# Softmax sums, reciprocals and weights on GpSimd instead of VectorE, in a one-core vision tower with a product-key expert layer

## The diff under test

The function `weights` moves from VectorE's program into GpSimd's, right behind each `exps_step`. There the sum of eight is three additions of halves (two of them in the used-up `exps_in`), the scale 2^15 is put into the sum, the reciprocal is a power with exponent -1, and the two copies of the weights are one product of 128 elements. VectorE's signal that places are ready (`s_ab`) and GpSimd's that weights are ready (`s_pk`) are now two, and TensorE waits for both. GpSimd waits, before it writes weights, until TensorE has turned those of two tiles before (`s_v`); VectorE waits, before it writes new scores, until GpSimd has read the old ones (`s_em`).

```diff
--- before.py
+++ after.py
@@ -103,6 +103,7 @@
 
         ident = sb("ident", [P, P])
         row_exp = sb("row_exp", [P, PICKS])
+        neg_one = sb("neg_one", [P, HEADS])
         neg_half = sb("neg_half", [P, PH])
 
 
@@ -383,7 +384,8 @@
         s_ex = sem("scores_ready")
         s_em = sem("exponents_ready")
         s_e = sem("exps_ready")
-        s_pk = sem("picks_ready")
+        s_ab = sem("pick_places_ready")
+        s_pk = sem("pick_weights_ready")
         s_v = sem("picks_turned")
         s_tv = sem("turned_in_sbuf")
         s_vf = sem("turned_free")
@@ -506,6 +508,7 @@
                                base=0, pattern=[[-1, P]], channel_multiplier=1).then_inc(s_const, 1)
             pool.memset(exps[:, :], 1.0)
             pool.memset(row_exp[:, :], float(np.exp(1.0))).then_inc(s_const, 1)
+            pool.memset(neg_one[:, :], -1.0)
             pool.memset(neg_half[:, :], -0.5).then_inc(s_const, 1)
             pool.iota(iota8[:, :], pattern=[[1, TOPK]], base=0, channel_multiplier=0,
                       allow_small_or_imprecise_dtypes=True).then_inc(s_const, 1)
@@ -574,6 +577,8 @@
             pool.wait_ge(s_b, 4)
             pool.tensor_tensor(q_scale[:, :], q_vare[:, :], neg_half[:, :], ALU.pow).then_inc(s_bpool, 1)
 
+            chain[0] += HALVES * BPH
+
             def exps_step(T):
                 pool.wait_ge(s_ex, T + 1)
                 later = score[:, :, 1:TOPK]
@@ -585,6 +590,24 @@
                                    row_exp[:, 0:HEADS * (TOPK - 1)].rearrange("p (h k) -> p h k", h=HEADS), e_in,
                                    ALU.pow).then_inc(s_e, 1)
 
+            def weights(T, r):
+
+                e3 = exps[:, :].rearrange("p (h k) -> p h k", h=HEADS)
+                pool.wait_ge(s_e, T + 1)
+                if T > 1:
+                    pool.wait_ge(s_v, T - 1)
+                by_4 = exps_in[:, 0:HEADS * 4].rearrange("p (h k) -> p h k", h=HEADS)
+                by_2 = exps_in[:, HEADS * 4:HEADS * 6].rearrange("p (h k) -> p h k", h=HEADS)
+                link(pool.tensor_tensor(by_4, e3[:, :, 0:4], e3[:, :, 4:8], ALU.add))
+                link(pool.tensor_tensor(by_2, by_4[:, :, 0:2], by_4[:, :, 2:4], ALU.add))
+                link(pool.tensor_tensor(norm_z[:, :], by_2[:, :, 0], by_2[:, :, 1], ALU.add))
+                link(pool.tensor_scalar(norm_z[:, :], norm_z[:, :], 1.0 / W_SCALE, None, ALU.mult))
+                link(pool.tensor_tensor(inv_z[:, :], norm_z[:, :], neg_one[:, :], ALU.pow))
+                pool.tensor_tensor(picks[:, r, 2, :, :].rearrange("p m (h k) -> p m h k", h=HEADS),
+                                   e3.unsqueeze(1).to_broadcast([P, 2, HEADS, TOPK]),
+                                   inv_z[:, :].unsqueeze(1).unsqueeze(3).to_broadcast([P, 2, HEADS, TOPK]),
+                                   ALU.mult).then_inc(s_pk, 1)
+
             def split_features(i, parts, par):
 
                 pool.wait_ge(s_fhi, i + 1)
@@ -603,14 +626,17 @@
             def block_rests(i, par):
                 product_rests(i, par, 0)
                 exps_step(2 * i + 2)
+                weights(2 * i + 2, 0)
                 product_rests(i, par, 1)
                 if i + 2 < NBLK:
                     split_features(i + 2, feat_parts[par], par)
                 exps_step(2 * i + 3)
+                weights(2 * i + 3, 1)
 
             split_features(1, feat_parts[1], 1)
-            exps_step(0)
-            exps_step(1)
+            for T in range(2):
+                exps_step(T)
+                weights(T, T)
             for i in range(NBLK - 1):
                 block_rests(i, i % 2)
             product_rests(NBLK - 1, 0, 0)
@@ -1044,6 +1070,7 @@
                 ins.then_inc(s_sim, 1)
 
             def turn_picks(i, r, sim_halves):
+                pe.wait_ge(s_ab, 2 * i + r + 1)
                 pe.wait_ge(s_pk, 2 * i + r + 1)
                 pe.wait_ge(s_vf, 2 * i + r + 1)
                 bank6_free(2 * i + r, sim_halves)
@@ -1439,9 +1466,12 @@
                 V.tensor_scalar(top_f[:, 0:HEADS, :], top_i[:, 0:HEADS, :], 2.0, None, ALU.mult)
                 V.tensor_copy(top_f[:, HEADS:PH, :], top_i[:, HEADS:PH, :])
 
-            def top_pairs(par, lk, between=None):
-
+            def top_pairs(T, lk, between=None):
+
+                par = T % 2
                 picked, picked4, picked2 = picked_2[par], picked4_2[par], picked2_2[par]
+                if T:
+                    dve.wait_ge(s_em, T)
 
                 for h in range(HEADS):
                     ins = V.max(score[:, h, :], pair_sums[:, h, :])
@@ -1481,20 +1511,7 @@
                 V.scalar_tensor_tensor(out=picks[:, r, 1, :, :],
                                        in0=upper[:, :].unsqueeze(1).to_broadcast([P, 2, PICKS]), scalar=-float(EB),
                                        in1=key_y.unsqueeze(1).to_broadcast([P, 2, PICKS]),
-                                       op0=ALU.mult, op1=ALU.add)
-
-            def weights(T, r, lk):
-
-                dve.wait_ge(s_e, T + 1)
-                e3 = exps[:, :].rearrange("p (h k) -> p h k", h=HEADS)
-                lk(V.tensor_reduce(norm_z[:, :], e3, AX_X, ALU.add))
-                lk(V.reciprocal(inv_z[:, :], norm_z[:, :]))
-                for m in range(2):
-                    ins = V.scalar_tensor_tensor(out=picks[:, r, 2, m, :].rearrange("p (h k) -> p h k", h=HEADS),
-                                                 in0=e3, scalar=W_SCALE,
-                                                 in1=inv_z[:, :].unsqueeze(2).to_broadcast([P, HEADS, TOPK]),
-                                                 op0=ALU.mult, op1=ALU.mult)
-                ins.then_inc(s_pk, 1)
+                                       op0=ALU.mult, op1=ALU.add).then_inc(s_ab, 1)
 
             def hots(T, lk):
 
@@ -1560,7 +1577,7 @@
                 products(i, par, 0)
                 if more:
                     top_keys(T + 2, lk)
-                    top_pairs(0, lk, (i - 1, 1) if i else None)
+                    top_pairs(T + 2, lk, (i - 1, 1) if i else None)
                     experts(0, lk)
                 hots(T + 1, lk)
                 if not more:
@@ -1569,23 +1586,19 @@
                 products(i, par, 1)
                 if more:
                     top_keys(T + 3, lk)
-                    weights(T + 2, 0, lk)
-                    top_pairs(1, lk)
+                    top_pairs(T + 3, lk)
                     experts(1, lk)
                 final(i, 0)
                 if more:
                     hots(T + 2, lk)
-                    weights(T + 3, 1, lk)
 
             top_keys(0, lk)
             top_pairs(0, lk)
             experts(0, lk)
             top_keys(1, lk)
-            weights(0, 0, lk)
             top_pairs(1, lk)
             experts(1, lk)
             hots(0, lk)
-            weights(1, 1, lk)
             for i in range(NBLK):
                 block_of_two(i, i % 2)
             final(NBLK - 1, 1)
```

## The computation

```python
def _L0_ffn_ref(x, w_q, bn_gamma, bn_beta, keys, down_embed, up_embed):
    H, KD, TOPK, NUM_KEYS = 8, 128, 8, 64
    b, n, d = x.shape
    ...
    sim = jnp.einsum('pbnhd,hkpd->pbnhk', q, keys)
    sx, ix = jax.lax.top_k(sim[0], TOPK)
    sy, iy = jax.lax.top_k(sim[1], TOPK)
    all_scores = (sx[..., :, None] + sy[..., None, :]).reshape(b, n, H, TOPK * TOPK)
    all_indices = (ix[..., :, None] * NUM_KEYS + iy[..., None, :]).reshape(b, n, H, TOPK * TOPK)
    scores, pk = jax.lax.top_k(all_scores, TOPK)
    indices = jnp.take_along_axis(all_indices, pk, axis=-1)
    wd = down_embed[indices]
    wu = up_embed[indices]
    h = jnp.einsum('bnd,bnhkd->bnhk', x, wd)
    h = gelu_new(h)
    h = jax.nn.softmax(scores, axis=-1) * h
    out = jnp.einsum('bnhk,bnhkd->bnd', h, wu)
    return out
```

## Baseline

| | before |
|---|---|
| median of 3 runs | 867.28 us (866.62 to 867.82) |
| the profiled execution | 868.22 us, span 866.4 us |
| TensorE matmul busy | 798.2 us (92%) |
| VectorE busy | 721.2 us (83%) |
| GpSimd busy | 439.8 us (51%) |
| ScalarE busy | 347.4 us (40%) |
| chain that ended last | TensorE 62%, VectorE 28%, issue 4%, GpSimd 3% |

### Profiler output for the unedited kernel

One profiled execution on the slowest core, in us unless ns is written; L12 is line 12 of the kernel. 1 busy time (PEld: TensorE's weight loads), 2 busy tenths in 40 slices (PEclk: granted clock), 3 DMA queues, 4 the chain that ended last, 5 costly groups with the idle time before them and its releaser, 6 DMA issues.

```text
span 866.4 us, 23203 instructions
## 1 busy us (share of the span) xinstructions
PE 798.2 (92%) x9676; PEld 635.1 (73%) x9676; DVE 721.2 (83%) x2442; ACT 347.4 (40%) x568; POOL 439.8 (51%) x247
## 2 busy tenths in 40 slices
PE   7878999989998988848999999999999999999878
PEld 5646768747777856646887887878878878788767
DVE  3876896765896579999999999999999999999990
ACT  0473430363422244334074263452651643534530
POOL 0210521202322144866585677658665857676681
PEclk9998999999999999868999999999999999999989
DMA  9802005900001140000000000000000000000000
GB/s 345 366 1 98 19 36 213 351 26 1 36 21 55 30 190 1 3 2 14 25 9 8 27 14 9 21 14 26 4 14 26 11 6 26 14 15 2 15 14 13
DMA packets 14265, 45.95 MB, mean 53 GB/s; under 512 B 1872, under 2 KB 10704, under 8 KB 12624
## 3 DMA queue, kind: packets, MB, share of 16 engines
q1 hardware_dynamic: 13152, 44.05, 13.4%
q10 hardware_dynamic: 1008, 0.42, 0.2%
HBM read 33.19 MB, written 11.27 MB: 51 GB/s over the span
## 4 chain that ended last, share of the span: by engine, by line
PE 62%; DVE 28%; issue 4%; POOL 3%; ACT 2%; DMA 0%; DVEq 0%; ACTq 0%
PE ps L1078 20%; PE ps L959 14%; PE ps L1065 7%; PE ps L1036 6%; PE ps L908 5%; PE ps L888 3%; DVE top_i L1436 3%; DVE arena L1264 3%; DVE arena L1245 2%; DVE arena L1519 2%; DVE top_v L1429 2%; DVE stats L1233 2%; PE ps L988 2%; DVE arena L1263 2%; POOL rstd L520 2%
## 5 line engine op out<-in xcount | busy, mean ns | idle before, releaser
L959 PE MATMUL ps<-arena 128*128 128x256 f16 x1728 | 200.8, 276 | 1.3 <-ACT arena L738 1.3
L1078 PE MATMUL ps<-arena 128*128 128x256 f16 x1728 | 199.9, 275 | 1.5 <-DVE arena L1542 1.5
L959 PEld LDWEIGHTS ps<-arena 128*128 128x128 f16 x1728 | 168.5, 99 | 28.7 <-issue 5.2
L1078 PEld LDWEIGHTS ps<-arena 128*128 128x128 f16 x1728 | 166.8, 98 | 30.6 <-issue 10.4
L599 POOL TENSOR_TENSOR arena<-arena 128x512 f16<-128x512 f32 x96 | 131.3, 1403 | 79.6 <-ACT arena L747 79.6
L584 POOL TENSOR_TENSOR exps<-row_exp,exps_in 128x56 f32<-128x56 f32 x18 | 166.9, 9273 | 1.4
L738 ACT ACTIVATE arena<-ps,act_scale 128x512 f32<-128x512 f32 x144 | 98.6, 686 | 85.7 <-PE ps L959 84.1
L520 POOL TENSOR_TENSOR rstd<-var_eps,neg_half 128x3 f32<-128x3 f32 x24 | 23.6, 985 | 181.6 <-DVE var_eps L1239 181.4
L747 ACT ACTIVATE arena<-arena 128x512 f16<-128x512 f32 x96 | 68.8, 778 | 84.5 <-DVE arena L1533 83.4
L908 PE MATMUL ps<-arena 128*128 128x384 f16 x504 | 87.3, 332 | 9.9 <-DVE arena L1219 4.5
L1065 PEld LDWEIGHTS ps<-arena 64*128 64x128 f16 x4608 | 63.6, 94 | 34.8 <-issue 21.8
(11 more groups left out here) (165 smaller groups left out, 1027.8 us busy)
## 6 DMA issues: line engine op xcount, KB each, us to landing
arena<-in_patches SPq DMA_DIRECT2D x4, 1152.0 KB, 12.5
arena<-in_up SPq DMA_DIRECT2D x1, 4096.0 KB, 26.9
up_parts_dram<-arena SPq DMA_DIRECT2D x1, 4096.0 KB, 11.2
arena<-in_down SPq DMA_DIRECT2D x1, 4096.0 KB, 14.2
arena<-up_parts_dram SPq DMA_DIRECT2D x1, 4096.0 KB, 12.9
arena<-in_patches SPq DMA_DIRECT2D x6, 384.0 KB, 12.2
resid_dram<-arena SPq DMA_DIRECT2D x6, 384.0 KB, 2.3
feat_dram<-arena SPq DMA_DIRECT2D x6, 384.0 KB, 2.9
```

Source lines behind the costliest of these rows:

```text
L959: ins = nc.tensor.matmul(ps[:, q % 2, b * GT:(b + 1) * GT], down_parts[:, 2 * q + b, w, c * EA:(c + 1) * EA], parts[:, x, c * GT:(c + 1) * ...
L1078: ins = nc.tensor.matmul(ps[:, 7, r * DIM:(r + 1) * DIM], act_parts[:, par, b, r * P:(r + 1) * P, x], up_parts[:, b, w, :], start=(b == 0 ...
```

## Timing with the edit

Run time went down by 0.5%.

| | before | after |
|---|---|---|
| median of 9 runs | 868.55 us (866.62 to 869.55) | 863.86 us (861.76 to 865.13) |
| span of the profiled execution | 866.4 us | 861.9 us |
| TensorE / VectorE / GpSimd busy | 798.2 / 721.2 / 439.8 us | 797.9 / 708.6 / 542.1 us |

The ratio is 0.995, 95% interval 0.994 to 0.996: faster by 0.5%. That is some 4.3 us by the ratio, which compares runs made beside each other, and 4.7 us between the two medians.

A forecast was written before the change was run, and what follows sets the result against it. TensorE was taken to bound the steady blocks, VectorE a little behind. Gains of 2.7 + 3 = 5.7 us, less 1 us taken back, gave 867.3 - 4.7 = 862.6 us, within 859.5 to 866.5.

The forecast's parts named there:

- the 1 us taken back: Allowance on the summed gain: new GpSimd work beside VectorE's one-hots may slow them a little, 1 us.
- 2.7 us of TensorE's waits can be won in the steady blocks: At the turn of first tiles' picks: of 12.1 us waiting for VectorE's weights, all but 9.4 can be won.
- the 9.4 us wait of the first block: TensorE's long wait for weights, claimed hidden: VectorE's selection and one-hots would have held TensorE a little later anyway.
- Outside the first and the last block TensorE's work covers VectorE's saving: Steady blocks: VectorE's saving of about 1.0 us per tile counts only where VectorE sets the pace.
- 3 us in the first and the last block, where VectorE sets the pace: VectorE's shorter work counts for two sets in the first block and one in the last, some 3 us.
- GpSimd needs 3.3 us per tile: Weights behind GpSimd's exponentials: power of 8 at 1.8 us, four small operations, a product and gaps, 3.3 us.
- The margin at the second tile's turn: Between GpSimd's weights being ready (638.2) and TensorE turning these picks (642.11): some 3.5 us left.
- The prediction's way to a slower kernel: GpSimd's small operations cost 9 us, overrunning margins by some 2.2 us in half the tiles: about 882 us; slower 0.08.

## Review

### Why the prediction was right, and which of its steps failed

**Main cause.** The kernel became 0.5% faster (868.55 to 863.86 us, 4.3 us by the ratio of runs made side by side) because the softmax weights of each block's *first* tile left VectorE. There they lay between the selection of the next tile's keys and of its pairs. TensorE waited for them in most blocks (0.3 to 0.6 us each in the steady ones), and they lengthened VectorE's stretch from the end of a block's products to the next block's one-hots, which TensorE meets in the end. That stretch fell from 14.4 to 13.7 us, and the time between TensorE's turns of two blocks' first tiles from 59.36 to 58.73 us. With only the first tiles' weights on GpSimd the ratio was 0.9946 (0.9932 to 0.9959), as much as with all (0.995). With only the second tiles' it was 1.0006 (0.9994 to 1.0018): VectorE lost as much work there, and nothing was won.

**The forecast time.** 862.6 us was forecast against a before of 867.3, so 4.7 us less. The medians of nine runs each differ by 4.7 us, and the ratio makes it 4.3. Direction, size and range held. That the figure is so close is partly luck: the terms were off in both directions, and the 1 us taken back was for VectorE's one-hots, which might be slowed by GpSimd. Their multiplications, the ones that run beside the new work, took 51.6 us in all before and after. In the two profiled executions the part that the change can touch became 5.7 us shorter, and what brings this down to 4.5 is 1.2 us ahead of the moved work, as told below.

**2.7 us of TensorE's waits can be won in the steady blocks.** The size nearly held: five blocks together took 3.1 us less, and 3.6 us with the wait of 0.45 us that ended ahead of them. The sixth did not change (59.06 and 59.09 us). TensorE's idle time from 446 to 802 us fell from 3.56 to 1.23 us. That the 9.4 us wait of the first block was worth little held too, though first for a reason that the prediction didn't name: an 8.1 us wait for GpSimd's feature split took its place. VectorE's one-hots then held TensorE at the end of that block, as before.

**Outside the first and the last block TensorE's work covers VectorE's saving.** This is the step that failed. The prediction put the steady gain down to the wait at the turn alone. When the whole change was made but VectorE repeated the old operations on constants, TensorE found its weights ready in the steady blocks, and no gain clear of noise was left: ratio 0.9995 (0.9984 to 1.0006). TensorE's waits inside the spreads (the matmuls that build the weight matrix from the one-hots) rose from 1.2 to 2.8 us, and a block took 59.15 us, a third of the way from 59.36 to 58.73. With the repeated work at the first tile's place alone the ratio was 0.9990 (0.9981 to 0.9999), about a fifth of the gain. Moving the weights on VectorE itself to ahead of the key selection took the steady waits away too, and the kernel became slower, 876.55 us, because the two products took 2.38 instead of 0.36 us beside GpSimd's subtractions and the stretch grew to 15.9 us. So taking away the wait gives a third to two fifths of the steady gain (59.15 and 59.10 us per block); for the rest VectorE has to be shorter as well at that place, or TensorE meets it later in the block. The sum came out because the change does both.

**3 us in the first and the last block, where VectorE sets the pace.** Somewhat too much. In the two traces, from the turn of tile 0's picks to that of tile 4 the time fell from 116.40 to 114.43 us, 2.0 us, of which 0.45 is the steady wait at tile 4. Between the last two turns it fell from 17.94 to 17.26, 0.7 us. That is 2.2 us outside the steady blocks. The change from the first turn to the end is 536.8 to 531.1 us, 5.7 us; the first turn itself came 1.2 us later (329.6 and 330.8 us). The moved work doesn't explain it: GpSimd's exponentials of tile 0, which it follows, already started 1.2 us later (315.33 and 316.55 us). The eight profiled executions have this turn at 329.6 to 331.8 us; what moves it stays open.

**GpSimd needs 3.3 us per tile.** Right for an undisturbed tile (3.4 us for tile 0), wrong for the rest: 6.4 us, because the work runs beside VectorE's one-hots. The margin at the second tile's turn was 1.1 us and not 3.5, and GpSimd had 0.6 us left before its next work. The forecast allowed for contention on the wrong side: of VectorE's operations beside it one grew, from 0.68 to 0.74 us, while GpSimd's first addition grew from 0.25 to 1.8. The prediction's way to a slower kernel (GpSimd overruns its margins, about 882 us) was therefore nearer than it looked: two more powers of 1.7 us per tile, 3.4 us in all, gave 923.84 us in the one run made.

### What to carry to other kernels

When two engines are both nearly full, a wait that is taken away can reappear at the place where they meet next (here two thirds of it did), unless the other engine's stretch up to there gets shorter too. So ask of a piece of work in which stretch it lies, not only how long it takes: 0.8 us at one tile was the whole gain here and at the other tile nothing. Moving only the part that lies in the binding stretch gives the gain and keeps the helper engine's margins; price the moved work beside what runs at its new place, not by a quiet instance.

### What the runs showed of the hardware

VectorE and GpSimd held each other's short operations up until the other's running one ended. GpSimd's addition of 32 elements took 0.25 us alone. Beside VectorE's one-hots of 8,192 elements it took 1.4 to 2.0 us, and in all 17 tiles it ended 0.1 us behind them (633.41 and 633.29 us in one). In the other direction, two products of 64 elements on VectorE, 0.36 us alone, took 2.1 to 2.5 us in the blocks where GpSimd's subtractions ran. The Trainium skill, SBUF — State Buffer, section "SBUF: two separate sides", states that a VectorE operation with two SBUF inputs and a GpSimd operation that reads SBUF take turns on a shared port pair, held "for the whole instruction". The two cases above agree. GpSimd's powers don't: while one of 9.27 us ran, from 622.28 to 631.55 us in the kernel after, VectorE's comparison with two SBUF inputs of 627.62 started and ended in its usual 1.22 us, and the next of 628.87 started and took its usual 4.42 us. The power itself took 9.27 or 9.28 us in all 18 tiles. A power of 8 elements was slowed a little beside VectorE, from 1.67 to 2.07 us. By these rows GpSimd's additions and subtractions and VectorE's operations with two SBUF inputs hold each other up, and GpSimd's powers do so hardly or not at all.

The clock was a second surprise. In the kernel with two more powers TensorE waited for 2.3 to 3.4 us at the second tiles' turns and for up to 2.0 us at the one-hots. Its granted clock over a block fell from 1.00 to 0.95, and behind a wait six matmuls took 1.46 us instead of 0.83, at the level of 1.2 GHz. The waits of 0.3 to 0.6 us in the steady blocks of the kernel before left it at 1.00.
